# Opening a mixture-of-experts stage with its shared tiles, with norms, choice of experts and weight preparation beside the steps

## What was changed

`Glu` takes a list of group sizes; the first expert stage now has six groups of (2, 4, 4, 5, 5, 5) tiles. The first group holds the two tiles that are wholly of shared features, so that its 8 steps multiply by no gates and wait for no table. Ahead of the first step stand only the norm and transposes of chunk 0, the splits of the first two weight tiles and a part of chunk 1's norm. The other pairs of token tiles are normed and transposed beside steps 0 to 5. The logits, the choice and the gates' transposes of chunk c stand beside steps 3+4c, 4+4c and 6+4c, for 4 token tiles at a time instead of 16, and each chunk's part of the table is stored by itself. The six blocks of weight preparation stand beside steps 26 to 39 on two PSUM banks, and the stores of the prepared weights and the loads of the scan stage are issued at step 52 instead of step 3. The order of the first loads changes as well: chunk 0 first, weight tiles between the chunks, the loads of the preparation last. The third stage, with the same weights, keeps its five groups of five.

```diff
+MOE_GROUPS = (2, 4, 4, 5, 5, 5)
@@ Tail
-            self.n = NCH if entry else 1
+            self.n = 1
-    def ready(self, e, c):
+    def ready(self, e, c, gates=True):
-        if self.route:
+        if self.route and gates:
             e.wait_ge(self.r_cH.sem, self.r_cH.at(1, c))
@@ Glu
+    SHARED = 2 * EINT // P
+        self.steps = [(g, c, t) for g, n in enumerate(sizes) for c in range(NCH) for t in range(n)]
+        self.gated = [j for j in range(N) if gates and self.tile(j) >= self.SHARED]
+    LATE = 52
     def piece(self, e, j):
+        if j not in self.gated:
+            return
...
+        if c not in [self.steps[x][1] for x in self.gated[:i]] and (self.opening or (self.guest and c == NCH - 1)):
+            self.before.store_gates(e, table, (c,))
...
     def sync(self, e, meanwhile=None):
-        if self.gates and not self.guest:
-            for j in range(2):
-                self.piece(e, j)
-            self.before.store_gates(e, self.gates[0])
-            for j in range(2, self.PIECES):
-                self.piece(e, j)
...
-                if j == 3 and meanwhile:
+                if j == self.LATE and meanwhile:
                     meanwhile(e)
     def tensor(self, e):
         if not self.guest:
             self.gu(e, 0)
+        if self.opening:
+            self.opening.pe(e, 0)
         for j in range(self.N):
             if j + 1 < self.N:
                 self.gu(e, j + 1)
+                if self.opening:
+                    self.opening.pe(e, j + 1)
             self.down(e, j)
@@ Glu.scalar: opening.act(j) behind the SiLU of step j, opening.act_late(j) behind its high part
@@ Glu.vector: opening.dve(j) ahead of the low part of step j, opening.dve_late(j) behind it
@@ Entry
-    ROUTES = {3: (0,), 5: (1,), 7: (2,)}
-    BLOCKS = {5: (0,), 6: (1,), 7: (2, 3)}
+    LOGITS = {3: 0, 7: 1, 11: 2, 15: 3}
+    TURN = {4: 0, 8: 1, 12: 2, 16: 3}
+    GATES = {6: 0, 10: 1, 14: 2, 18: 3}
+    BLOCKS = {26: 0, 29: 1, 33: 2, 35: 3, 37: 4, 39: 5}
+    SCALES = {27: 0, 30: 1, 34: 2, 37: 3}
     def tensor(self, e):
+        for p in range(2):
+            self.tail.pe(e, 0, 2 * p + 1)
+
+    def pe(self, e, j):
         t, ps = self.tail, self.k.psum
+        if j + 2 < self.PAIRS:
+            t.home = ps[:, 7, :]
+            t.pe(e, (j + 2) // 2, 2 * (j % 2) + 1)
+        t.home = ps[:, 4, :]
+        if j in self.GATES:
+            t.pe(e, self.GATES[j], 6)
+        if j in self.LOGITS:
+            e.wait_ge(self.k.s_init.sem, self.k.s_init.at(2))
+            if self.LOGITS[j]:
+                e.wait_ge(t.r_cH.sem, t.r_cH.at(1, self.LOGITS[j] - 1))
+            t.pe(e, self.LOGITS[j], 4)
+        if j in self.TURN:
+            t.pe(e, self.TURN[j], 5)
+        t.home = None
+        if j in self.BLOCKS:
+            e.wait_ge(t.r_cH.sem, t.r_cH.at(1, NCH - 1))
+            self.prep.tensor(e, self.BLOCKS[j])
...
+    def dve(self, e, j):
+        t = self.tail
+        if j + 2 < self.PAIRS:
+            t.home = self.k.psum[:, 7, :]
+            t.low(e, (j + 2) // 2, j % 2)
+            t.home = None
+
+    def dve_late(self, e, j):
+        t = self.tail
+        if j + 3 < self.PAIRS:
+            t.norm(e, (j + 3) // 2, (j + 3) % 2)
+        if j + 4 < self.PAIRS:
+            t.add(e, (j + 4) // 2, j % 2)
+            t.stats(e, (j + 4) // 2, j % 2)
+        if j in self.TURN:
+            t.choose(e, self.TURN[j], self.k.psum[:, 4, :])
+        if j in self.BLOCKS:
+            self.prep.sums(e, self.BLOCKS[j])
+        if j in self.SCALES:
+            self.prep.scales(e, self.SCALES[j])
@@ program, sync queue
             e.dma_start(k.ident[:], ins["ident"]).then_inc(k.s_const.sem, 16)
+            entry.chunk(e, 0)
             e.dma_start(k.gw[:], ins["gate_w"]).then_inc(k.s_const.sem, 16)
             e.dma_start(k.fold[:], ins["add_parts"]).then_inc(k.s_const.sem, 16)
-            entry.sync(e)
+            moe.first(e, range(1))
+            entry.chunk(e, 1)
+            moe.first(e, range(1, 2))
+            for c in range(2, NCH):
+                entry.chunk(e, c)
+            moe.first(e, range(2, MOE_G))
             prep.load(e)
-            moe.first(e)
```

More of the change, by code:

```diff
@@ L270, in pe @@
             if self.entry and c:
-                e.wait_ge(self.s_xL.sem, self.s_xL.at(p + 1, c - 1))
+                e.wait_ge(self.s_xL.sem, self.s_xL.at(p, c))
             if self.spare:
@@ L497, in early_at, with __init__ @@
         return Glu.ffn_raw_at(k) - 4 * 4 * Glu.WCOLS
-    def __init__(self, k, tag, groups, G, pack, gates, before, tail, handed=False):
-        self.prev = self.next = None
+    def __init__(self, k, tag, sizes, pack, gates, before, tail, handed=False):
+        self.prev = self.next = self.opening = None
         self.handed, self.hands, self.guest = handed, False, False
         tail.spare = True
-        self.k, self.NG, self.G, self.pack, self.gates = k, groups, G, pack, gates
+        self.k, self.NG, self.sizes, self.pack, self.gates = k, len(sizes), sizes, pack, gates
+        self.tiles, G = sum(sizes), max(sizes)
+        self.G = G
         self.before, self.tail = before, tail
         k.kind = "glu_"
-        self.S = NCH * G
-        self.N = N = groups * self.S
+        self.steps = [(g, c, t) for g, n in enumerate(sizes) for c in range(NCH) for t in range(n)]
+        self.index = {at: j for j, at in enumerate(self.steps)}
+        self.N = N = len(self.steps)
+        self.gated = [j for j in range(N) if gates and self.tile(j) >= self.SHARED]
         self.R = G if gates else self.FFN_RAW
[L509 to L512, removed]
+        self.s_raw = [Sem(k, f"raw{i}" if gates else f"ffn_raw{i}", total=16 * self.tiles // self.R) for i in range(self.R)]
+        self.s_gp = [Sem(k, f"gate_piece{i}", total=32 * len(self.gated[i::self.PIECES])) for i in range(self.PIECES)] if gates else []
+        self.s_wH = Sem(k, "wH", total=self.tiles)
+        self.s_wL = Sem(k, "wL", total=self.tiles)
         self.s_gu = Sem(k, "gu", total=N)
         self.s_silu = Sem(k, "silu", total=N)
-        self.s_tu = Sem(k, "tu", total=N) if gates else None
+        self.s_tu = Sem(k, "tu", total=len(self.gated)) if gates else None
         self.s_h = Sem(k, "h", total=N)
@@ L519, in __init__ @@
         self.s_dn = Sem(k, "dn", total=N)
-        self.s_acc = Sem(k, "acc", total=NCH * (groups - 1))
+        self.s_acc = Sem(k, "acc", total=NCH * (self.NG - 1))
         a = Arena(k, tag)
@@ L545, in place, with tile, ends, used @@
     def place(self, j):
-        g, s = divmod(j, self.S)
-        c, t = divmod(s, self.G)
-        return g, c, t
+        return self.steps[j]
+    def tile(self, j):
+        g, c, t = self.steps[j]
+        return sum(self.sizes[:g]) + t
+    def ends(self, n):
+        g, c = divmod(n, NCH)
+        return self.index[g, c, self.sizes[g] - 1] + 1
+    def used(self, n):
+        for g, size in enumerate(self.sizes):
+            if n < size:
+                return self.index[g, NCH - 1, n] + 1
+            n -= size
     def behind(self, j):
@@ L570, in clear, with first @@
             self.prev.before.ready(e, NCH - 1)
-    def first(self, e):
-        for t in range(self.R):
+    def first(self, e, tiles=None):
+        for t in tiles or range(self.R):
             e.dma_start(self.raw[:, t, :], self.pack[t]).then_inc(self.s_raw[t].sem, 16)
@@ L583, in piece @@
     def piece(self, e, j):
+        if j not in self.gated:
+            return
         g, c, t = self.place(j)
-        at, cols = j % self.PIECES, slice(c * CHUNK, (c + 1) * CHUNK)
+        i = self.gated.index(j)
+        at, cols = i % self.PIECES, slice(c * CHUNK, (c + 1) * CHUNK)
         table, ones = self.gates
-        cuts = expert_rows(g * self.G + t)
-        if j >= self.PIECES:
-            e.wait_ge(self.s_tu.sem, self.s_tu.at(j - self.PIECES + 1))
+        cuts = expert_rows(self.tile(j))
+        if c not in [self.steps[x][1] for x in self.gated[:i]] and (self.opening or (self.guest and c == NCH - 1)):
+            self.before.store_gates(e, table, (c,))
+        if i >= self.PIECES:
+            e.wait_ge(self.s_tu.sem, self.s_tu.at(i - self.PIECES + 1))
         for lo, hi, x in cuts:
@@ L612, in sync @@
                 g, c, t = self.place(j)
[L613 to L616, removed]
+                if c == 0 and self.tile(j) + self.R < self.tiles:
+                    self.again(e, self.tile(j))
                 if j + self.PIECES < self.N:
                     self.piece(e, j + self.PIECES)
-                if j == 3 and meanwhile:
+                if j == self.LATE and meanwhile:
                     meanwhile(e)
@@ L639, in gu @@
         k, b = self.k, 2 * (j % 2)
+        n = self.tile(j)
+        slot = n % self.G
         if g == 0 and t == 0:
-            self.before.ready(e, c)
+            self.before.ready(e, c, not self.opening)
         if c == 0:
-            e.wait_ge(self.s_wL.sem, self.s_wL.at(g * self.G + t + 1))
```

(136 more changed lines are left out.)

## The program it belongs to

```python
def moe(h, gate_w, w13, w2, sw13, sw2):        # h: 2048 x 256
    scores = softmax(h @ gate_w.T)             # 16 experts
    topk_w, topk_ids = top_k(scores, 6)
    topk_w = topk_w / (topk_w.sum(-1) + 1e-20)
    combine = sum_k topk_w * one_hot(topk_ids) # 2048 x 16
    out = sum_e combine[:, e] * (silu(g_e) * u_e) @ w2[e].T   # g_e, u_e = halves of h @ w13[e].T, 176 each
    return out + swiglu(h, sw13, sw2)          # shared, 352 hidden features

x = x + 0.5 * moe(layernorm(x), ...)           # stage 1: the change is here
x = x + mamba(layernorm(x), ...)               # selective scan
x = x + 0.5 * moe(layernorm(x), ...)           # same weights as stage 1
x = x + 0.5 * ffn(layernorm(x), ...)           # with Hadamard transforms
x = x + attention(layernorm(x), ...)
x = x + 0.5 * ffn(layernorm(x), ...)
```

## Baseline

| | |
|---|---|
| time, median of 3 (lowest to highest) | 2053.77 us (2049.4 to 2055.87) |
| profiled execution: its time / its span | 2049.59 us / 2047.8 us |
| mean granted TensorE clock | 0.965 |
| TensorE matmul busy, share of the span | 1858.8 us, 91% |
| VectorE busy | 1347.8 us, 66% |
| ScalarE busy | 931.8 us, 46% |
| GpSimd busy | 570.5 us, 28% |

### Its profile

How to read it: one execution, slowest core, us unless ns; L and a number is a source line. 1 busy time by engine, 2 the same in 40 slices (tenths; PEclk the granted TensorE clock), 3 DMA queues, 4 the chain that set the end, 5 groups by cost and what they waited for, 6 DMA issues and landing times.

```text
span 2047.8 us, 26256 instructions
## 1 busy us (share of the span) xinstructions
PE 1858.8 (91%) x9448; PEld 1409.5 (69%) x9448; DVE 1347.8 (66%) x1832; ACT 931.8 (46%) x1767; POOL 570.5 (28%) x382
## 2 busy tenths in 40 slices
PE   5699999999789798998768999999999968999898
PEld 2488888888344343544326888888888866776787
DVE  4656556567299999989996566565775444665433
ACT  1323333233477577766532333233333336887322
POOL 1620000000087678677850000000000024555000
PEclk8799999999899899998999999999999997999899
DMA  4253223210022122122313132232120025553100
GB/s 177 79 166 101 70 96 102 63 63 32 21 76 69 57 67 66 61 66 65 106 49 97 63 101 85 78 102 66 62 87 24 1 53 112 112 110 67 32 21 21
DMA packets 86892, 150.86 MB, mean 74 GB/s; under 512 B 14377, under 2 KB 24233, under 8 KB 86249
## 3 DMA queue, kind: packets, MB, share of 16 engines
q1 hardware_dynamic: 86760, 149.17, 25.5%
HBM read 134.84 MB, written 14.29 MB: 73 GB/s over the span
## 4 chain that ended last, share of the span: by engine, by line
PE 52%; DVE 11%; issue 5%; ACT 5%; DMA 1%; SPq 1%; POOL 0%; DVEq 0%; ACTq 0%; POOLq 0%
PE psum L159 12%; PE psum L160 12%; PE psum L161 12%; DVE scan_state L1414 6%; PE psum L1262 4%; PE psum L1175 3%; PE psum L1763 1%; PE psum L1202 1%; DVE scan_state L1421 1%; PE psum L1183 1%; PE psum L1234 1%; PE psum L1742 1%; ACT psum L1361 1%; ACT attn_p L1895 1%; PE psum L1780 1%
## 5 line engine op out<-in xcount | busy, mean ns | idle before, releaser
L1077 POOL TENSOR_TENSOR scan_state<-scan_delta_u,scan_B_rows 128x1024 f32<-128x1024 f32 x128 | 302.9, 2377 | 169.2 <-PE psum L1262 118.5
L159 PE MATMUL psum<-xnT_hi,moe_w_hi 128*128 128x512 f32 x800 | 317.1, 396 | 6.7 <-DVE moe_w_lo L716 6.7
L160 PE MATMUL psum<-xnT_lo,moe_w_hi 128*128 128x512 f32 x800 | 314.9, 394 | 0.0
L161 PE MATMUL psum<-xnT_hi,moe_w_lo 128*128 128x512 f32 x800 | 312.5, 391 | 0.0
L1414 DVE TENSOR_TENSOR_SCAN scan_state<-psum,scan_state 128x1024 f32<-128x1024 f32 x128 | 292.2, 2283 | 4.7 <-ACT psum L1361 4.5
L788 DVE TENSOR_TENSOR moe_gated_up<-moe_gate_rows,psum 128x512 f32<-128x512 f32 x200 | 137.5, 688 | 236.1 <-PE psum L161 151.6
L743 ACT ACTIVATE moe_hidden<-psum 128x512 f32<-128x512 f32 x200 | 119.6, 598 | 373.5 <-PE psum L161 373.5
L410 POOL TENSOR_SCALAR rstd<-mean_var 128x2 f32<-128x2 f32 x48 | 10.6, 220 | 973.1 <-DVE mean_var L444 972.3
L1262 PE MATMUL psum<-scan_state,ident 128*128 128x512 f32 x512 | 252.8, 618 | 0.0
L159 PE MATMUL psum<-moe_w_hi,moe_hidden_hi 128*128 128x256 f32 x800 | 227.3, 284 | 10.5 <-DVE moe_hidden_lo L809 9.3
L161 PE MATMUL psum<-moe_w_hi,moe_hidden_lo 128*128 128x256 f32 x800 | 227.1, 284 | 0.0
(11 more groups left out here) (215 smaller groups left out, 3520.3 us busy)
## 6 DMA issues: line engine op xcount, KB each, us to landing
scan_B_rows<-scan_B SPq DMA_DIRECT2D x128, 256.0 KB, 3.0
moe_gate_rows<-gate_table SPq DMA_DIRECT2D x176, 128.0 KB, 2.9
moe_w_raw<-moe_pack SPq DMA_DIRECT2D x50, 384.0 KB, 3.7
attn_stack<-attn_rows SPq DMA_DIRECT2D x96, 128.0 KB, 5.7
moe_gate_rows<-gate_table SPq DMA_DIRECT2D x32, 224.0 KB, 2.9
ffn_w_raw<-ffn_pack SPq DMA_DIRECT2D x16, 384.0 KB, 3.7
moe_gate_rows<-gate_table SPq DMA_DIRECT2D x32, 160.0 KB, 2.6
moe_gate_rows<-gate_table SPq DMA_DIRECT2D x24, 192.0 KB, 2.9
```

Source lines behind the costliest of these rows:

```text
L159: e.matmul(out, wH, xH, start=start, stop=False)
L160: e.matmul(out, wH, xL, start=False, stop=False)
L161: return e.matmul(out, wL, xH, start=False, stop=stop)
L1077: e.tensor_tensor(self.st[q % self.NBUF][:], self.dtu[:, 2 * h:2 * h + 2, :], self.Bs[:, q % self.RING, :].unsqueeze(1).broadcast_to([P, 2 ...
```

## Measured

Faster: a run takes 1.3% less time than it did.

The changed kernel takes 2024.69 us (median of 4, 2023.42 to 2031.03) against 2053.64 us before (median of 4): 29 us or 1.3% faster, ratio 0.9872 with a 95% interval of 0.9848 to 0.9896, so between 21 and 31 us. The profiled execution's span is 2021.5 us against 2047.8 us.

What follows compares the result with a forecast made beforehand. The prediction took matmuls to bound the expert stage, at 4.18 us a step. Its terms, 58 - 24 - 8 - 7 + 5 = 24 us faster, gave 2030 us, range 2017 to 2045.

Steps and rivals of the forecast that it cites:

- The lead: Ahead of the expert stage: first step starts at about 17 us instead of 75.24 us, taking 58 us off the path.
- The moved work: Entry's transposes, preparation blocks and logits (twice 5.4 us) moved into TensorE's stream: 31 us at mixed clock, about 24 at full.
- Stalls of the opening and of the four choices: Beside steps 0 to 5, VectorE's added work stalls 8 us; four choices cost 6 to 8 us, taken as 7.
- GpSimd's contention: First steps slow by about 10 us under GpSimd's preparation work; half returns near step 40, so 5 us gained.
- The strongest way to the other side: VectorE lags, gates' table comes late, TensorE idles at lower clock for eight or more of first 24 steps: 2063 us.

## Looking back

### Why the prediction was right

The prediction said 2030 us, 24 us faster, in a range of 2017 to 2045 us; measured were 2024.7 us, 29 us faster. It held that the matmul stream of 100 steps bounds the expert stage and that an early first step is worth its whole lead less what is moved into the stream and less the stalls there. That is what the traces show. **The main cause of the gain:** the first expert matmul starts at 13.0 us instead of 75.2 us, 62.2 us earlier, and the stage from first to last matmul is only 33.6 us longer. The prediction's terms, one by one:

- *The lead.* It was put at 58 us, from a first step at 17 us. It is 62.2 us. The first tokens are loaded first and the bookkeeping of the gates' weights stands behind the norm, so chunk 0's low part is ready at 12.9 us instead of 15.6 us, and the matmul follows it.
- *The moved work.* It was put at 24 us at the full clock. With GpSimd's work left out of both kernels the stage takes 425.9 us before (71.45 to 497.3) and 459.3 us after (12.85 to 472.2), 33.5 us more; TensorE's waits from the first step to 212 us are 6.7 us, so the moved work is what is left, 26.8 us. TensorE's busy time in the two stages bears it out: 423.9 and 451.0 us, 27.1 us more. Converting durations taken at the lower level of the clock was the right step, but the two figures behind it were both off and nearly cancelled. The entry's matmuls add up to 42.3 us of pipeline time in the old trace, some 40 without chunk 0's transposes, where the prediction counted 31: the logits' matmuls with their turns are 17.9 us, not twice 5.4. And they shrank to 30.1 us in the new trace, by a factor of 0.71, where the prediction took 24/31 or 0.77. The granted clock was 0.66 to 0.83 from 30 to 80 us in the old trace, behind TensorE's idle gaps of 5.0 and 4.0 us between short bursts, and 1.00 in the new one. The Trainium skill, page "TensorE: Matmul & The Clock Gate", Part 1, says that the gate knows two levels, 1.2 and 2.4 GHz, and that an idle array falls back to the lower; these rows agree with it.
- *Stalls of the opening and of the four choices.* They were put at 15 us (8 + 7) and are 6.7 us. This is the term that was mis-sized most. VectorE is fuller beside the steps but seldom last: in steps 0 to 5 the waits for norms and transposed parts are 0.17 to 0.48 us each. At the first choice TensorE waits 2.7 us, since the choice stands ahead of the low part of chunk 3 that step 6 needs; at each of the other three 0.8 to 0.9 us. The choice holds up ScalarE as well: at the second one ScalarE's SiLU, behind a table load of 1.28 us, and VectorE's part of the choice both end at 68.6 us. A faster choice on VectorE alone would therefore win little there (not tried).
- *GpSimd's contention.* The prediction took 5 us off, half of an estimated 10 us. The slowing is real, but it moved and did not go: within the stage GpSimd's work costs 7.5 us before and 7.7 us after, by the two kernels without it. What fell away is about 1.6 us by which it held up the first weight split, and that is already in the lead.

By the last expert matmul the sum with the measured terms is 62.2 - 26.8 - 6.7 - 0.2 = 28.5 us, and that matmul is 28.6 us earlier; since the moved work was taken as what is left, only the busy time above checks the split between the terms. Against the 24 us forecast the lead was 4 us too small, the moved work 3 us too small, the stalls 8 us too large and the contention 5 us too favourable. That the total came within 5 us is in part luck: the errors offset each other. The lead itself is uncertain by some 2 us, since two executions of the same entry, up to the point where GpSimd starts, differed by 2.2 us.

The strongest way to the other side, that TensorE idles through the opening and its clock stays low, did not come. The seven matmuls up to 16.1 us take 0.56 to 0.77 us each and the following ones 0.39 to 0.40, so the slow start is over after 3 us; the longest stall up to 200 us is 2.7 us, and no stall of TensorE up to there is put down to the gates' table. VectorE does stand idle for up to 2.4 us ahead of its product with the gates, with no releaser in the trace, but TensorE waits 0.9 us at most there.

The gain is not one part's. With only the preparation of the later weights moved beside the steps the kernel took 2034.8 us (11 to 23 us faster than before, first expert matmul at 46.3 us). With only the chunks' entry beside the steps and the preparation put back in front it took 2045.4 us (3 to 14 us faster, first expert matmul at 55.5 us), because the preparation then waits 15.9 us for its own loads and 8.1 us for VectorE with TensorE idle. Both together took 2024.7 us. In the traces the expert stage of the three ends 15.3, 2.7 and 28.6 us ahead of the kernel before, as if 10.6 us came only with both. The times don't show this: the medians of the two parts are 21 and 10 us below that of the kernel before, 31 us together, and both at once gave 29 us. Whether the parts simply add up is open, and so is how much the preparation's late loads cost the second of them.

### What to carry to other kernels

Work that precedes a matmul stream costs its latency, and inside the stream it costs only its matmuls at the full clock: here a first step 62 us earlier cost 27 us of stream and 7 us of stalls. Price the moved matmuls from rows at the full clock, and the stalls from the slack that the neighbour engines have in one step, not from their added busy time. Look for a first piece of work that needs the fewest inputs, such as the shared tiles without gates, and ask of work on an off-path engine whether its cost is contention: moving it from the first steps to later ones saved nothing within the stage.

### What the hardware showed

GpSimd's two-input operations slow VectorE's, but not all of VectorE's. With both operands in SBUF the product of hidden parts takes 2.13 us on average instead of 0.69 and the weights' low part 2.06 instead of 0.95 us in the 34 us with GpSimd's work, while the product with one operand in PSUM stays at 0.68 us. The Trainium skill, page "SBUF — State Buffer", section "SBUF: two separate sides", calls the port pair of VectorE and GpSimd an exclusive lock, taken by an instruction for its whole length, and names VectorE instructions with two SBUF inputs, against a GpSimd instruction that reads SBUF, among those that need it. The trace agrees with that for GpSimd's TENSOR_TENSOR: the 4.83 us product ends 0.55 us behind GpSimd's 4.60 us one. It shows something else for its TENSOR_SCALAR: during the eight of 229.3 to 239.7 us, about 1.3 us each, VectorE's operations with two inputs in SBUF took 0.69, 0.95, 0.89, 0.69 and 0.69 us, at most 0.2 us more than without GpSimd's work.
